# Waits for landed transfers between GpSimd's groups of indirect transfers

## What was changed

Before a group of eight transfers in the first product and in the expansion, and before a group of four in the second product, GpSimd waits on the semaphore of the last transfer of the group in front. The first turn of the expansion stands ahead of the loop, so that its first group has nothing to wait for.

```diff
-        def sparse_product(name, table, beside):
+        def sparse_product(name, table, beside, burst):
...
                     def fetch(i, j, done=None):
                         h = j * SOME // HALF
+                        if j * SOME % burst == 0 and j > 0:
+                            pool.wait_ge(fetched[j * SOME - 1], i * 16 + 16)
+                        elif j * SOME % burst == 0 and done is not None:
+                            pool.wait_ge(fetched[TURN - 1], i * 16)
                         if done is not None:
                             pool.wait_ge(summed, done[j])
...
-        sparse_product("spmm1", h_table[0], CountAndBias)
+        sparse_product("spmm1", h_table[0], CountAndBias, HALF)
...
-        sparse_product("spmm2", h_table[1], RankBySource)
+        sparse_product("spmm2", h_table[1], RankBySource, SOME)
...
-                with pool.Fori(0, E_TURNS) as i:
+                def turn(i):
                     done = loaded(mybir.EngineType.Pool, somes_done[0:1, bass.ds(i * TURN_SOMES, TURN_SOMES)],
                                   TURN_SOMES, S_TILES, CLAMPED, least=1)
                     for j in range(TURN_SOMES):
                         h = j * SOME // HALF
                         if j * SOME % HALF == 0:
                             pool.wait_ge(extras, (2 * i + h + 1) * 3)
+                            if h > 0:
+                                pool.wait_ge(scattered[HALF - 1], i * 16 + 16)
+                            else:
+                                need(pool, scattered[TURN - 1], i * 16)
...
+                turn(0)
+                with pool.Fori(1, E_TURNS) as i:
+                    turn(i)
```

## What the kernel has to compute

```python
def spmm(h):                       # layer 0, used twice
    msg = h[src] * edge_w[:, None]
    agg = jax.ops.segment_sum(msg, dst, num_segments=N)
    return agg + self_w[:, None] * h
h = spmm(x @ W1 + b1)
h = relu((h - bn_mean) * rsqrt(bn_var + BN_EPS) * bn_gamma + bn_beta)
h = spmm(h @ W2 + b2)
...
# layer 1: attention over the edges, softmax by row = src, k and v taken at col = dst
scores = einsum('ehd,ehd->eh', q[row], k[col]) / sqrt(HEAD_DIM) + edge_emb @ eb_w.T + eb_b
attn = softmax of scores within each row
out = segment_sum(attn[..., None] * v[col], row) @ out_w.T + out_b
```

## The kernel as it stood

| what | value |
|---|---|
| time, median of three | 9485.49 us |
| the profiled execution, its span | 9484.39 us, 9482.8 us |
| busy PE / DVE / POOL / ACT | 6750.0 / 5792.0 / 6065.5 / 2588.0 us |
| fetches, POOL L1561 | 3136, mean 994 ns, 3117.8 us, from 428.1 us to 5354.0 us |
| scatters, POOL L1919 | 1568, mean 960 ns, 1504.6 us, from 5560.5 us to 7541.6 us |
| DMA, queue of GpSimd's transfers | 15.1% of 16 engines' span |

### Profiler output for the unedited kernel

The page is one execution under the profiler, slowest core; times in us unless marked ns, Lnnn a source line. Parts: engine busy times, 40 slices in busy tenths (PEclk is TensorE's granted clock), DMA queues, the critical chain, the costliest instruction groups (busy, mean ns, idle before and its releaser), DMA issues. The chain is left out here.

```text
span 9482.8 us, 197307 instructions
## 1 busy us (share of the span) xinstructions
PE 6750.0 (71%) x37588; PEld 5404.0 (57%) x37589; DVE 5792.0 (61%) x15905; ACT 2588.0 (27%) x8623; POOL 6065.5 (64%) x6650
## 2 busy tenths in 40 slices
PE   6688888888577777777777376666666477754774
PEld 5555565665466666666666344444444366643663
DVE  7544444445466666666666555555555466678887
ACT  7311111111233333333333110000000044435884
POOL 5477777777565555555555757777777665544665
PEclk7688888998677677776777587887777799987997
DMA  1233344433411111111111233333333355533663
GB/s 45 58 105 105 107 107 110 110 107 101 121 45 42 43 43 41 41 42 40 40 40 40 66 107 114 113 114 113 113 113 113 130 140 138 138 97 93 165 164 96
DMA packets 1043674, 868.47 MB, mean 92 GB/s; under 512 B 188169, under 2 KB 936313, under 8 KB 1043625
## 3 DMA queue, kind: packets, MB, share of 16 engines
q0 software_dynamic: 179664, 437.87, 15.1%
q1 hardware_dynamic: 643032, 319.49, 12.8%
q10 hardware_dynamic: 220928, 110.57, 4.0%
HBM read 578.04 MB, written 287.84 MB: 91 GB/s over the span
## 5 line engine op out<-in xcount | busy, mean ns | idle before, releaser
L1561 POOL DMA_INDIRECT spmm_rows<-h_table,spmm_index_ring x3136 | 3117.8, 994 | 1731.1 <-issue 861.1
L1640 PE MATMUL bank<-spmm_rows,spmm_hot 128*128 x6660 | 1806.3, 365 | 146.3 <-SPq L1536 105.8
L1919 POOL DMA_INDIRECT kv_sorted<-expand_payload,expand_where_ring x1568 | 1504.6, 960 | 498.6 <-issue 399.1
L1640 PEld LDWEIGHTS bank<-spmm_rows,spmm_hot 128*128 128x128 f32 x6660 | 1398.8, 252 | 590.3 <-issue 568.0
L1612 DVE TENSOR_TENSOR region_ab<-region_ab,bank 128x128 f32 x3330 | 957.4, 288 | 1201.0 <-PE bank L1640 791.0
L1940 PE MATMUL bank<-region_ab,expand_hot_t 128*128 x3336 | 1122.7, 496 | 733.8 <-DVE expand_hot_t L1957 733.8
L1974 DVE SCALAR_TENSOR_TENSOR expand_payload<-expand_payload,region_c,bank 128x256 f32 x1668 | 801.5, 481 | 879.4 <-SPq L1881 620.3
L1940 PEld LDWEIGHTS bank<-region_ab,expand_hot_t 128*128 128x128 f32 x3336 | 772.1, 242 | 942.4 <-issue 816.0
L808 PE MATMUL bank<-spmm_beside_hot_hi,spmm_beside_hot_lo 128*128 128x98 bf16 x1568 | 555.7, 354 | 485.2 <-issue 485.2
L845 ACT COPY spmm_beside_next_slot<-bank 128x98 f32<-128x98 f32 x1568 | 377.4, 241 | 1896.2 <-PE bank L808 1888.7
L518 PE MATMUL bank<-spmm_beside_upto,spmm_beside_highs 128*98 128x128 bf16 x1568 | 687.9, 439 | 253.3 <-issue 250.4
(11 more groups left out here) (357 smaller groups left out, 11845.7 us busy)
## 6 DMA issues: line engine op xcount, KB each, us to landing
score_k_rows<-kv_sorted SPq DMA_DIRECT2D x420, 288.0 KB
mix_mixed<-kv_sorted SPq DMA_DIRECT2D x420, 256.0 KB
spmm_beside_attr_sb<-in_edge_attr_dram ACTq DMA_DIRECT2D x390, 256.0 KB
spmm_rows<-h_table,spmm_index_ring POOLq DMA_INDIRECT x3136
kv_sorted<-expand_payload,expand_where_ring POOLq DMA_INDIRECT x1568
kv_sorted<-spmm_beside_blank SPq DMA_DIRECT2D x1, 15232.0 KB
kv_sorted<-spmm_beside_blank SPq DMA_DIRECT2D x98, 136.0 KB
h_table<-region_ab SPq DMA_DIRECT2D x28, 448.0 KB, 3.0
```

What stands on the lines that cost most here:

```text
L1561: nc.gpsimd.indirect_dma_start(rows[:, k, :], None, table, bass.IndirectOffsetOnAxis(ap=index_ring[:, h, k % HALF:k % HALF + 1], axis=0)). ...
L1640: last = nc.tensor.matmul(sums_of(k), hot[:, k // HOTS % HOT_GROUPS, k % HOTS, :], tile_of(rows, place[k % HALF]), start=True, stop=True)
L1919: nc.gpsimd.indirect_dma_start(kv_sorted, bass.IndirectOffsetOnAxis(ap=where_ring[:, h, k % HALF:k % HALF + 1], axis=0), payload[:, k, 0:R ...
```

## Expected

The prediction took GpSimd's transfers to set the pace in the first product and expansion, with room in the second product. It summed 9485 + 420 + 270 + 40 = 10215 us, range 10030 to 10420 us.

## Timing with the edit

Slower: a run takes 9.4% more time than it did.

The changed kernel took 10372.23 us (median of 8 executions, 10363.53 to 10378.85) against 9484.48 us of the kernel before (median of 8, 9477.92 to 9491.27). The ratio is 1.0936, 95% interval 1.0924 to 1.0947: 9.4% slower. The profiled executions have spans of 10364.1 and 9482.8 us, so 881.3 us are to be found.

A forecast was written before the change was run, and what follows sets the result against it.

The forecast's parts named there:

- both streams are set by GpSimd and have no slack: First product and expansion: GpSimd sets the pace, transfers start 0.30 us after one another, and it now waits for nothing.
- The first product's term: First product: 195 added waits of 2.4 us would be 470 us, taken as 420 us.
- the discount: First product: 470 us lowered to 420, since edge-attribute copies sharing the DMA engines may fall elsewhere.
- The expansion's term: Expansion: added waits before groups of eight scatters cost 270 us, with landing about 1.5 us after a transfer's end.
- 195 waits of 1.3 us, with restart 1.4: Expansion: each of 195 added waits costs 1.3 us, with restart 1.4, giving 270 us.
- The second product's term: Second product: 372 waits of about 1.4 us, 520 us, mostly hidden in GpSimd's 785 us waiting for TensorE; 40 us remain.
- The rival that the kernel gets faster: All 4704 transfers: an emptied queue shrinks each by over 0.17 us, ending near 9400 us; chance of over 0.2% faster 0.05.

## Looking back

### Why the prediction was right in direction and range, and which of its terms missed

**The main cause.** GpSimd sets the pace of the first product and of the expansion: transfers follow one another 0.30 us apart, 0.94 to 0.96 us each at their median. The change makes GpSimd stand still before each group of eight, until the last transfer of the group in front has landed and GpSimd has started again: 2.50 us on the mean in the first product and 2.31 us in the expansion, in place of 0.30. That cost 424.9 us in the first product and 396.1 us in the expansion, 821 of the 881 us that the profiled execution is longer. With the same wait instructions aimed one group further back, at landings long over, the kernel took 9485.03 us, as long as before (ratio 1.0002, 0.9992 to 1.0012). Aimed at the last but one transfer they cost 4.2% in place of 9.4%. With twice as many in the first product its loss doubled.

**That both streams are set by GpSimd and have no slack** was right. Doubling the waits of the first product took its loss from 425 to 876 us. Halving those of the expansion, with none in the products, took its loss from 396 to 199 us. Each is one execution; in the second TensorE's granted clock was 0.56 on the mean, but GpSimd's added idle time before the scatters, 203 us, accounts for the loss.

**The first product's term, 420 us, came out at 424.9 us, by errors that cancelled.** The prediction had 195 waits of 2.4 us, 470 us, and took 50 us off because other copies share the DMA engines; no run shows that discount. The 2.4 us came from a misread row. It took a transfer that ended at 1502.57 us for the last of its group of eight and got 3.1 us to SyncE's refill of the indices. Counting from the start of the stage, the transfer begun at 1502.87 us is the 832nd, 104 times eight. So that one was the last; it ended at 1503.81, and the refill came 1.84 us later. The trace of the changed kernel has nearly the same distance, 1509.69 to 1511.51. Less 0.4 us, which the prediction took for SyncE's own steps, landing was put at 2.7 us after the transfer's end; measured are about 1.56 us, as the median from a fetch's start to its landing is 2.5 us, which leaves SyncE 0.3 us. Against this stood a missing term: GpSimd was assumed to begin as soon as the data had landed. A typical gap is 2.44 us, so starting again takes about 0.9 us more. The wait thus costs 2.2 us over the usual gap and not 2.4, and the discount hid the rest. That the total agrees within 5 us is luck.

**The expansion's term was mis-sized, 270 us against 396.1 measured.** Here the landing was read rightly, about 1.5 us after the end. The step that failed is "195 waits of 1.3 us, with restart 1.4": it gave 0.1 us to starting again. A gap is 2.31 us where the landing is 2.4 us from the start, 1.44 us from the end, so starting again takes about 0.9 us here too, and a wait costs 2.0 us over the usual gap. This 126 us is most of the 157 us by which the measured 10372.23 us lies above the predicted 10215.

The Trainium skill, DMA: Bandwidth & Descriptors, section "Anatomy of one DMA — SWDGE (gpsimd) path", puts some 2.0 us of fixed cost on a DMA from GpSimd, most of it the confirmation that the last byte has landed. The trace roughly agrees, with 2.5 and 2.4 us from issue to landing. The Trainium skill's Perfetto Trace Analysis, section "Per-instruction lifecycle: what the profiler-reported window actually captures", says that the profile's end of such an instruction is the end of making descriptors and not of moving data; the trace agrees, as the landing comes about 1.5 us behind that end.

**The second product's term, 40 us, came out at 66.7 us.** That its waits would mostly hide in GpSimd's waiting for TensorE was right: 391 waits at the expansion's 2.0 us would be about 780 us if all were exposed, and GpSimd's wait for TensorE fell from 807 to 125 us. But the room is nearly used up, and a wait cost at least 2.0 us and not the 1.4 of the prediction; that this is why more stuck out is argued, not shown apart. With the wait on the last but one transfer the stage lost 15.0 us.

**The rival that the kernel gets faster,** because GpSimd would issue faster with an emptied queue, asked for over 0.17 us a transfer and did not happen: a fetch took 980 ns against 994 on the mean, a scatter 959 against 960. Even the 14 ns need not come from an emptied queue, since a fetch took 984 ns with the waits one group back. They are worth 45 us of GpSimd's time in 3136 fetches, a twentieth of what the waits cost.

**Causes that were ruled out.** TensorE's granted clock fell in the first product from 0.86 to 0.79 and its busy time for the same 8048 matmuls rose by 185 us. But in one execution of a kernel whose first product has no added wait, at a clock of 0.55, that product took only 31 us longer. And 330 us of GpSimd's idle time in the expansion stand under VectorE in the changed kernel; the gaps ahead of a group under that name are as long as those under the landing (2.29 and 2.31 us in two neighbouring groups), and they shrink alike to 1.04 us when the awaited transfer is one earlier.

### What to carry to other kernels

A wait for one's own last transfer costs a whole round trip each time, here 2.3 to 2.5 us of standing still in place of 0.30, wherever the issuing engine sets the pace; where the engine waits for another anyway, most of it hides (66.7 us for 391 waits in the second product). A wait one group further back was free here; it held nothing back in the two streams that GpSimd paces, as by the 2.5 us to the landing and 1.25 us between starts only about two transfers are under way there (an estimate). Before reading a latency from a trace, count transfers from the stage's start to know which is the last of its group: one off is 1.25 us off.

### What the runs showed of the hardware

- GpSimd starts its next indirect transfer about 0.9 us after a landing that it stood waiting for (gaps of 2.44 and 2.31 us, landings 1.56 and 1.44 us after the end of the awaited transfer), although 0.30 us is all that lies between two transfers without such a wait. Which part of the 0.9 us is the semaphore's way and which the start of the transfer was not tried.
- A wait for a landing that is already in costs nothing that these runs can show: with the same waits aimed one group further back the kernel took 1.0002 times as long as before (0.9992 to 1.0012).
- ScalarE, released by the same landing through two semaphores and SyncE, starts 0.70 us ahead of GpSimd in the one wait that was read (7015.69 against 7016.39 us).
- TensorE's granted clock was lower in the slower kernels: 0.86, 0.82, 0.79 and 0.73 of full speed in the first product at stage lengths of 2117, 2333, 2542 and 2993 us for the same 8048 matmuls. Its busy time rises with that, 1778 to 2125 us, and makes it look busier than its work is. The stage's length alone doesn't set the clock: in one execution with no added wait in this stage it was 0.55 at 2148 us, with TensorE busy for 2066 us. What brought it down there is open.
